# Feed-forward products as plain fp32 matmuls in a cross-attention and feed-forward kernel

## What was changed

Both feed-forward products become one plain fp32 matmul for each block, in place of three in fp32r: the weights are used as loaded, and the splitting of weights, tokens and hidden values is gone (`wi_hi`, `wi_low`, `wo_hi`, `wo_low`, `x2t_low`, `keep_hi`, `hidden_low`). The copy of the chosen expert's first weights is half as large. The centring of x for the attention moves from ScalarE to GpSimd. The orders of work of all engines but SyncE are set anew, fillers included (329 before, 259 after). The diff, cut to its core:

```diff
 GpSimd
+            def centre(t):
+                pool.wait_ge(aggr_done, t + 1)
+                if t >= 4:
+                    pool.wait_ge(xc_turned, (t - 4) // 2 + 1)
+                pool.tensor_scalar(xc[:, t % 4], x_sb[:, t], -1.0, mean_var[:, t, 0:1], ALU.mult, ALU.add
+                                   ).then_inc(xc_done, 1)
...
 ScalarE
-                act.copy(wi_sel[:, u % 2:u % 2 + 1], wi_all[:, bass.ds(expert, 1)].bitcast(F32)).then_inc(wi_chosen, 1)
-            def centre(t):
-                act.activation(xc[:, t % 4], x_sb[:, t], ACT.Identity, bias=mean_var[:, t, 0:1], scale=-1.0
-                               ).then_inc(xc_done, 1)
+                act.copy(wi_sel[:, u % 2], wi[:, :, bass.ds(expert * F, F)]).then_inc(wi_chosen, 1)
...
-            def keep_hi(u, q):
-                act.copy(hid_hi[:, q], hid[:, q]).then_inc(hid_hi_done, 1)
...
 VectorE
-            def x2t_low(s):
-            def hidden_low(u, q):
-                dve.tensor_tensor(hid_lo[:, q], hid[:, q], hid_hi[:, q].bitcast(F32), ALU.subtract
-                                  ).then_inc(hid_lo_done, 1)
...
 TensorE, first product
                 for c in range(2):
                     for k in range(KC):
-                        hi = x2t_hi[:, s % 2, k]
-                        pe.matmul(dst(c), weight(0, k, c), hi, start=(c == 0 and k == 0), stop=False,
-                                  skip_group_check=True)
-                        pe.matmul(dst(c), weight(1, k, c), hi, start=False, stop=False, skip_group_check=True)
-                pe.wait_ge(x2t_lo_done, s + 1)
-                for c in range(2):
-                    for k in range(KC):
-                        last = pe.matmul(dst(c), weight(0, k, c), x2t_lo[:, s % 2, k], start=False,
-                                         stop=(k == KC - 1), skip_group_check=True)
+                        last = pe.matmul(ps_hid[q][:, c * GROUP:(c + 1) * GROUP], weight(k, c), x2t[:, s % 2, k],
+                                         start=(c == 0 and k == 0), stop=(k == KC - 1), skip_group_check=True)
...
 TensorE, second product
-                        pe.matmul(y[:, half(t)], hid_hi[:, q, c, toks], weight(0, c), start=False, stop=False,
-                                  skip_group_check=True)
-                        pe.matmul(y[:, half(t)], hid_hi[:, q, c, toks], weight(1, c), start=False, stop=False,
-                                  skip_group_check=True)
...
+                        last = pe.matmul(y[:, half(t)], hid[:, q, c, t * P:(t + 1) * P], weight(c), start=False,
                                          stop=(q == 1 and c == 1), skip_group_check=True)
...
 TensorE, the order after the change, from the turn of slot 0
             turn_x2n(0)
             keep_warm(12)
             first_product(0, 0)
             turn_probs(ATT[4])
             first_product(0, 1)
             pe.wait_ge(x2t_done, 1)
             rank(ATT[3])
             readout(ATT[4])
             keep_warm(33)
             second_product(0, 0)
             keep_warm(3)
             second_product(0, 1)
             pe.wait_ge(total_done, 4)
             turn_x2n(1)
             keep_warm(6)
             first_product(1, 0)
             pe.wait_ge(x2t_done, 2)
             turn_x2n(2)
             first_product(1, 1)
             pe.wait_ge(x2t_done, 3)
             rank(ATT[4])
             first_product(2, 0)
             second_product(1, 0)
...
```

More of the change, by code:

```diff
@@ L175, in xattn_ffn @@
         b_out_ready = sem("b_out_ready")
[L176 to L179, removed]
         stats_done = sem("stats_done")
@@ L211, in xattn_ffn @@
         x2_turned = sem("x2_turned")
-        x2t_hi_done = sem("x2t_hi_done")
-        x2t_lo_done = sem("x2t_lo_done")
+        x2t_done = sem("x2t_done")
         first_done = sem("first_done")
@@ L398, in _ @@
                                pattern=[[1, P]], channel_multiplier=-1).then_inc(before_ready, 1)
+            centre(0)
+            centre(1)
             first_scale(ATT[0])
+            centre(2)
+            centre(3)
+            centre(4)
+            centre(5)
             first_scale(ATT[1])
+            centre(6)
+            centre(7)
             first_scale(ATT[2])
             second_scale(ATT[0])
+            scatter(0)
+            centre(8)
+            centre(9)
+            centre(10)
+            centre(11)
+            scatter(1)
             first_scale(ATT[3])
-            scatter(0)
             second_scale(ATT[1])
-            scatter(1)
             scatter(2)
             scatter(3)
+            centre(12)
+            centre(13)
+            centre(14)
+            centre(15)
+            second_scale(ATT[2])
             first_scale(ATT[4])
-            second_scale(ATT[2])
+            scatter(4)
             second_norm(0)
-            scatter(4)
             scatter(5)
@@ L418, in _ @@
             scatter(9)
+            scatter(10)
             second_norm(1)
-            scatter(10)
             scatter(11)
             second_norm(2)
-            second_norm(3)
-            second_norm(4)
+            send(0, 0)
             second_scale(ATT[4])
             scatter(12)
+            second_norm(3)
             scatter(13)
@@ L429, in _ @@
             scatter(15)
-            send(0, 0)
+            second_norm(4)
             send(0, 1)
+            send(1, 0)
+            send(1, 1)
             second_norm(5)
-            send(1, 0)
-            second_norm(6)
-            send(1, 1)
             send(2, 0)
             send(2, 1)
+            second_norm(6)
             second_norm(7)
@@ L454, in choose_weights @@
             def choose_weights(u):
-                act.wait_ge(wi_lo_done, E)
+                act.wait_ge(wi_loaded, 16)
                 expert, start = choice.take(u)
@@ L515, in keep_x2t @@
                     act.wait_ge(first_done, 2 * (s - 1))
-                act.copy(x2t_hi[:, s % 2], ps_turn[:, :]).then_inc(x2t_hi_done, 1)
+                act.copy(x2t[:, s % 2], ps_turn[:, :]).then_inc(x2t_done, 1)
             def bend(u, q):
@@ L530, in bend @@
                     e = u - (SLOTS - 1)
-                    act.wait_ge(hid_hi_done, n - 1)
-                    act.wait_ge(hid_lo_done, n - 1)
+                    act.wait_ge(second_done, n - 1)
                     for c in range(2):
@@ L571, in _ @@
             act.dma_start(b_in_sb[:, :], b_in).then_inc(b_in_loaded, 16)
-            centre(0)
-            centre(1)
             keep_xc_t(0)
-            centre(2)
-            centre(3)
             exps(0)
             exps(1)
-            centre(4)
-            centre(5)
+            keep_xc_t(1)
             keep_probs_t(ATT[0])
-            keep_xc_t(1)
-            centre(6)
             biases()
-            centre(7)
-            keep_xc_t(2)
             exps(2)
             exps(3)
+            keep_xc_t(2)
+            keep_probs_t(ATT[1])
+            add_square(0)
+            add_square(1)
             keep_xc_t(3)
[L590 to L594, removed]
+            add_up(ATT[0])
             exps(4)
-            add_up(ATT[0])
-            centre(10)
             exps(5)
@@ L600, in _ @@
             exps(7)
+            keep_probs_t(ATT[2])
             keep_xc_t(4)
-            centre(11)
-            keep_probs_t(ATT[2])
             add_square(2)
             add_square(3)
-            centre(12)
+            add_up(ATT[1])
             keep_xc_t(5)
-            wi_hi(0)
-            wi_hi(1)
-            add_up(ATT[1])
+            add_square(4)
+            add_square(5)
+            add_square(6)
+            add_square(7)
             exps(8)
             exps(9)
-            centre(13)
+            keep_xc_t(6)
@@ L614, in _ @@
             exps(10)
[L615 to L619, removed]
             exps(11)
-            add_square(6)
-            add_square(7)
+            keep_xc_t(7)
             keep_probs_t(ATT[3])
-            keep_xc_t(7)
             choose_weights(0)
             add_up(ATT[2])
-            wo_hi(1)
+            exps(12)
+            exps(13)
+            exps(14)
+            exps(15)
             keep_x2t(0)
@@ L647, in _ @@
[L647 to L650, removed]
+            add_up(ATT[3])
             add_square(13)
             add_square(14)
-            keep_hi(1, 0)
+            keep_x2t(1)
+            choose_weights(2)
+            bend(1, 0)
+            keep_x2t(2)
             add_square(15)
-            keep_hi(1, 1)
+            bend(1, 1)
+            choose_weights(3)
             add_up(ATT[4])
             bend(2, 0)
+            bend(2, 1)
@@ L658, in _ @@
             keep_x2t(3)
[L659 to L662, removed]
             bend(3, 0)
-            keep_hi(2, 1)
             choose_weights(4)
             bend(3, 1)
-            keep_hi(3, 0)
-            keep_hi(3, 1)
+            keep_x2t(4)
             bend(4, 0)
+            choose_weights(5)
             bend(4, 1)
             keep_x2t(5)
-            choose_weights(5)
```

(254 more changed lines are left out.)

57 lines of the change are left out of this document (4 added, 53 removed).

## The program it belongs to

```python
x = x + xattn(layernorm(x), ctx, mask)        # x 32x64x256, ctx 32x64x256, fp32
x = x + ffn(layernorm(x), ...)
# xattn: softmax(h @ ctx^T / sqrt(256), masked) @ ctx, per batch
# ffn: two experts, 256 -> 512 -> 256, chosen per token by argmax of a 2-way gate
h0 = gelu(x @ W0a^T + b0a);  out0 = h0 @ W0b^T + b0b
h1 = relu(x @ W1a^T + b1a);  out1 = h1 @ W1b^T + b1b
out = out0 * mask0 + out1 * (1 - mask0)
```

## The kernel as it stood

| | before |
|---|---|
| time, median of 3 runs | 113.92 us (113.66 to 114.06) |
| the profiled execution's own time | 113.35 us |
| its span | 111.5 us |
| busy TensorE | 96.7 us (87%) |
| busy VectorE | 72.4 us (65%) |
| busy ScalarE | 78.0 us (70%) |
| busy GpSimd | 57.5 us (52%) |
| TensorE's granted clock, mean of the span | 0.97 |

### One profiled run, no edit

The page is one execution under the profiler, slowest core; times in us unless marked ns, Lnnn a source line. Parts: engine busy times, 40 slices in busy tenths (PEclk is TensorE's granted clock), DMA queues, the critical chain, the costliest instruction groups (busy, mean ns, idle before and its releaser), DMA issues.

```text
span 111.5 us, 3110 instructions
## 1 busy us (share of the span) xinstructions
PE 96.7 (87%) x1080; PEld 90.1 (81%) x1080; DVE 72.4 (65%) x219; ACT 78.0 (70%) x189; POOL 57.5 (52%) x79
## 2 busy tenths in 40 slices
PE   3948998785997998979898999999999999999800
PEld 4937796663996896859798999999999999999700
DVE  6424886946899579796879746776396765252710
ACT  0725984994999899969699599879597724565000
POOL 2923130387472874788236777198547117444060
PEclk9996799999999999999999999999999999999985
DMA  2999999994223022281160122432431102202011
GB/s 43 300 286 400 416 375 416 379 367 176 68 96 96 6 96 96 39 249 55 52 190 3 51 99 95 146 96 84 82 124 47 53 0 93 96 6 94 0 47 47
DMA packets 8836, 15.22 MB, mean 136 GB/s; under 512 B 1267, under 2 KB 5363, under 8 KB 8565
## 3 DMA queue, kind: packets, MB, share of 16 engines
q1 hardware_dynamic: 6944, 10.52, 28.0%
q0 software_dynamic: 1536, 4.23, 10.8%
q10 hardware_dynamic: 340, 0.27, 1.5%
HBM read 10.79 MB, written 4.23 MB: 135 GB/s over the span
## 4 chain that ended last, share of the span: by engine, by line
PE 43%; ACT 11%; SPq 11%; DMA 11%; DVE 10%; issue 6%; ACTq 2%; POOLq 1%; POOL 1%; DVEq 0%
DMA x_sb<-x 11%; PE ps_y L1143 7%; PE ps_y L1137 7%; PE ps_y L1135 7%; PE ps_hid L1096 6%; PE ps_hid L1098 6%; PE ps_hid L1102 6%; ACT wi_sel L462 3%; SPq L273 3%; SPq L270 3%; SPq L279 2%; SPq L267 2%; DVE gate_prod L744 2%; DVE wi_all L770 2%; PE ps_turn L1071 2%
## 5 line engine op out<-in xcount | busy, mean ns | idle before, releaser
L1004 PE MATMUL ps_y<-zeros 128*128 128x128 bf16 x329 | 24.2, 234 | 1.7 <-POOL ident L387 1.7
L381 POOL DMA_INDIRECT out<-out_sb,slot_rows x16 | 17.0, 1063 | 15.5 <-DVE out_sb L816 7.8
L1004 PEld LDWEIGHTS ps_y<-zeros 128*128 128x128 bf16 x329 | 22.1, 106 | 2.6 <-DVE zeros L854 1.6
L367 POOL DMA_INDIRECT routed<-rows,place x16 | 16.4, 1024 | 6.2 <-issue 5.4
L809 DVE TENSOR_TENSOR hid_lo<-hid,hid_hi 128x512 fp32r<-128x512 f32 x18 | 12.6, 701 | 10.7 <-ACT hid_hi L547 10.1
L1137 PE MATMUL ps_y<-wo_all,hid_hi 128*128 (+1 forms) x72 | 17.8, 281 | 0.0
L1135 PE MATMUL ps_y<-wo_all,hid_hi 128*128 (+1 forms) x72 | 17.8, 281 | 0.0
L547 ACT CAST hid_hi<-hid 128x512 fp32r<-128x512 f32 x18 | 11.2, 625 | 6.1 <-DVE hid L799 3.6
L1096 PE MATMUL ps_hid<-x2t_hi,wi_sel 128*128 128x256 f32 x56 | 14.2, 289 | 0.3 <-DVE hid L799 0.3
L375 POOL TENSOR_SCALAR x2n<-slot_rows 128x256 f32<-128x256 f32 x16 | 9.8, 618 | 9.1 <-DMA slot_rows<-routed 8.9
L799 DVE SCALAR_TENSOR_TENSOR hid<-ps_hid,bias_sel,curve 128x256 f32<-128x256 f32 x28 | 12.0, 477 | 2.9 <-ACT curve L527 2.7
(11 more groups left out here) (95 smaller groups left out, 194.0 us busy)
## 6 DMA issues: line engine op xcount, KB each, us to landing
slot_rows<-routed SPq DMA_DIRECT2D x8, 260.0 KB, 2.7
x_sb<-x SPq DMA_DIRECT2D x8, 256.0 KB, 8.9
ctx_t_sb<-ctx_t SPq DMA_DIRECT2D x8, 256.0 KB, 8.9
ctx_sb<-ctx SPq DMA_DIRECT2D x8, 256.0 KB, 10.7
wi<-w_in SPq DMA_DIRECT2D x1, 1024.0 KB, 9.3
wo<-w_out SPq DMA_DIRECT2D x1, 1024.0 KB, 12.8
gate_rows<-gate_w ACTq DMA_DIRECT2D x1, 256.0 KB, 6.6
routed<-rows,place POOLq DMA_INDIRECT x16, 2.9
```

The lines of the kernel that those rows point to most:

```text
L367: pool.indirect_dma_start(routed, bass.IndirectOffsetOnAxis(ap=place[:, t:t + 1], axis=0), rows[:, t], None).then_inc(scattered[A.a], 16)
L381: pool.indirect_dma_start(out, bass.IndirectOffsetOnAxis(ap=ids, axis=0), out_sb[:, s % 2, t], None).then_inc(stored[s % 2], 16)
L1004: pe.matmul(ps_y[1][:, 0:P], zeros[:, :], zeros[:, :], start=True, stop=True)
```

## Measured

The kernel now needs 4.8% more time.

The changed kernel takes 118.94 us (median of 10 runs, 118.5 to 119.81); the kernel before took 113.63 us beside it (10 runs, 112.98 to 114.31). The ratio is 1.0475, with a 95% interval of 1.0436 to 1.0514: slower by 4.4 to 5.1%. The profiled execution took 118.64 us; its span is 116.9 us, 5.4 us longer than before (111.5).

A forecast was written before the change was run, and what follows sets the result against it. TensorE was taken as the bound: slot 1 turned at 49 us, products to about 110, span near 116, time 2 us above, near 118, put at 117.5 us, range 111 to 121.5.

The forecast's parts named there:

- The price of a half: Feed-forward products on TensorE: four plain fp32 matmuls at 0.44 us, 1.76 us per half, 0.36 us more than before.
- The rival reading: Feed-forward products: score-column halves do not overlap, so a half takes 1.08 us and the kernel about 105 us; faster 0.24.
- the full stretch: TensorE after 60 us, busy 10.00 of 10 us to 70 us; splitting and centring removed there was to bring nothing.
- slot 0's turn: Start of the feed-forward part on TensorE: slot 0 turned at 37 us instead of 38.97.
- slot 1's: Slot 1's turn on TensorE, about 12 us after slot 0's: four halves 7.0, probabilities, readout and ranks about 2, fillers about 2.6.
- The sum: TensorE from 49 us: 32 halves (56.3), seven turns (3.1), eight bias pairs (8 x 0.24), without a gap to about 110 us.
- the 32 halves behind the turn of slot 1: Feed-forward products on TensorE from 49 us on: 32 halves, put at 56.3 us.
- The end behind the products: From the last product to the span's end: six us as before, so the span ends near 116 us.
- the 118 us of the sum: Whole kernel: span near 116 us plus 2 us; put at 117.5 because slot 1 could come some us sooner.

## Afterwards

### Why the prediction was right

The main cause is TensorE's pace in plain fp32. A half product takes it 1.73 us instead of about 1.40, and TensorE does little else from 50 us to the end of the products. This is shown by putting three fp32r matmuls for each block back into the changed kernel, with its orders and its centring left alone and the splitting work left out: 108.39 us instead of 118.94, and products that end 10.93 us sooner. Plain fp32 alone, put into the kernel before, took 123.63 us against 114.36. The change's orders and centring then give back about 4.9 us of the 10.3 that this adds to the products' end; what is left is the measured 5.4 us of span.

**The price of a half.** I had no plain fp32 matmul of that shape to read and took it from a transposition, 0.11 us for 128 fp32 columns, as long as 256 columns in fp32r, and from the two records that an fp32 matmul leaves: 0.44 us a matmul, 1.76 a half. That a matmul's record costs as much for each column as a transposition's was a guess, and it came out: 0.216 us for 256 columns against 0.110 for 128. Measured: 0.216 us from record to record, 0.431 us a matmul, 1.73 a half. The Trainium skill's page "FP8 and Floating Point Precision", in "TensorE Precision Notes", counts four passes through the array for true fp32; an estimate from that, 4 x 256 columns at 2.4 GHz, is 0.427 us, and the trace agrees with 0.431, though it shows two records for a matmul and not four passes.

**The rival reading.** I gave the other side 0.24, since the 64 columns of a score matmul cost 0.068 us from start to start, which scaled to 256 columns is 0.27 us a matmul and would have made the half cheaper than before. It would hold only if the score matmuls of the two halves of the array's columns ran one after the other. They did not. At the pace measured now 64 columns alone would be 0.431/4 = 0.108 us, and in the changed kernel's trace the 32 records of a group of scores start in pairs, the two of a pair 7 ns apart and the pairs 59 ns apart, while the two records of one matmul of the products are 216 ns apart. So those matmuls overlap, and a per-matmul time taken from them is too low.

**What the lighter engines bring.** I said that relief of ScalarE and VectorE helps only ahead of the full stretch. The times came out (slot 0's turn forecast at 37 us, measured 36.32; slot 1's at 49, measured 49.19), but the source was not what I thought, and to that extent this was luck. With the splitting taken out of the kernel before and nothing moved, slot 0 was turned at 39.03 us, no sooner than 38.97. The start was won by the new orders together with the centring on GpSimd. With the centring back on ScalarE, well spread, and the kernel otherwise as changed, the turn came at 38.66 us; about 1 us of that delay is a load of x that landed late in that execution (11.84 us instead of 10.87). Even so the products ended at 112.92 us, 2.9 us sooner than with plain fp32 alone in the old orders: most of what was given back is the orders'.

**The sum.** Products to about 110 us, forecast; 110.86 measured. Two errors nearly cancel in it: the 32 halves behind the turn of slot 1 were put at 56.3 us and took 55.2, and I counted no gap there, where there were 1.5 us of fillers, short ranks and one wait for a copy. The end behind the products stayed at 6.0 us. I took half a microsecond off the 118 us of the sum, in case slot 1 came sooner. It did not: its rows were normalized at 48.65 us, behind scatter and reload, and TensorE was busy with slot 0 up to 49.19. The measured 118.94 us lies 1.4 us above 117.5 and in the range.

### What to carry to other kernels

Fewer instructions on the engine that bounds are not less time there: price the new instruction in array time for its own type, and take that from a neighbour that runs alone in the array, not from small matmuls that overlap in it. Work taken off engines that are not the bound, 45 us here, buys next to nothing where the bounding engine is full (0.7 us in the kernel before, with the splitting gone and nothing moved); it has to be turned into an earlier start by a new order, and that start is all it can buy. When an operation is moved between engines to undo a change, first see when its inputs arrive in the trace: centrings put ahead of their statistics made the kernel 125.98 us, the same centrings put where the statistics were there 121.53. And look whether the loads landed at the same time in both traces: a difference of 1 us between two executions can be a load.

### What was not expected of the hardware

TensorE's clock gave way behind some of its waits. In the changed kernel the longest wait of TensorE after its first matmul is 1.0 us, and the granted clock is 1.00 in every stretch up to 110 us. With the centring put back on ScalarE ahead of its statistics (125.98 us), TensorE waited 1.67 us at 22.7 us and 2.63 us at 33.7, and the page's row of the granted clock (40 slices of 3.1 us, tenths of full speed) shows two drops, one behind each of these waits:

```profile
PEclk9999999967985599999999999999999999999995
```

Not every wait does this. In the same execution a wait of 2.23 us ahead of 13.30 us left the clock at 1.00 from 10 to 20 us:

```profile
13.30 0.23 PE L912 MATMUL ps_score<-penalty,batch_of 32*128 32x64 bf16 x2 [2.23 <-ACT probs_t L480]
...
24.38 0.44 PE L930 MATMUL ps_score<-ident,probs 128*128 128x128 f32 x2 [1.67 <-ACT probs L473]
```

A wait of 1.68 us in the kernel before with plain fp32 alone left it at 1.00 too. The kernel before itself waited 2.03 us up to 8.80 us and had 0.74 from 10 to 15 us. The length of a wait alone does not tell, and these runs do not show what does.

At 0.56 from 36.3 to 43.8 us, near the lower of its two levels (1.2 of 2.4 GHz), the same 32 score records took 1.98 us instead of 1.15. The kernel's fillers, which look like waste in the table of groups (19.7 us of busy TensorE after the change), fill such waits; no run here takes them out.

The weight loads of plain fp32 fit beneath the matmuls: 190 ns each, one for each record, and records follow each other every 216 ns. In fp32r, with a load of 188 ns and a matmul every 118 ns, the load was as busy as the matmuls (10.00 of 10 us from 60 to 70 us); in plain fp32 it is at 8.84. What the pace would be without the loads no run shows.
